# One expert register loaded per step, between the products, and four kept results, in a two-layer kernel with mixture-of-experts gates on one core

## The chip, the cores and the metric

The kernel runs on one core of one Trainium2 chip. Its time is the device time of one execution, in microseconds. The trace shows the core's engines: PE (TensorE, with its weight loads listed as PEld), DVE (VectorE), ACT (ScalarE), POOL (GpSimd) and SP (SyncE). Each engine has a sequencer that runs its program in order; waits on semaphores, register operations and register loads are the sequencer's own work, and its rows carry a "q" behind the engine's name.

## The reference, cut to what matters

Two layers are applied to `x` of 16 x 512 tokens with 128 numbers each. In each layer an attention result is multiplied by the silu of a mixture-of-experts result, and the product is added to `x`. The part in question is the mixture: each token belongs to one of 8 experts, and its expert has a hidden layer of 512.

```python
# layer 0; layer 1 has relu, its own weights, and a softmax gate on the result
_, topk_idx = jax.lax.top_k(logits, TOP_K)
e_star = jnp.max(topk_idx, axis=-1)
for i in range(NUM_EXPERTS):
    h = jax.nn.gelu(flat_x @ w1[i] + b1[i], approximate=False)
    y = h @ w2[i] + b2[i]
    out = jnp.where((e_star == i)[:, None], y, out)
...
xn = _layernorm(x, axis=-1)
s = _L0_attn_ref(xn, ...)
g = _silu(_L0_ffn_ref(xn, ...))
x = x + s * g
```

## The kernel before

Each layer normalises `x`, finds each token's expert, runs its attention, and then runs an expert stage. The routing sorts the tokens by expert into tiles of 256 (`TS`), so that each tile has one expert only; there are 39 tiles (`MT`), some with padding. POOL scatters the rows of the tokens into the sorted order (L410), and DVE writes the number of each tile's expert into `tile_expert`, a row of 40 whole numbers in SBUF (L922). The stages follow one another: the next layer, or the output, begins when the last result of the expert stage is stored.

The expert stage works through the 39 tiles in steps, and every engine has its own program for it, with waits on semaphores between them. All engines' `experts` functions have the same frame: some steps written out, a hardware loop (`Fori`) over the middle, and the rest written out. For PE and DVE a loop body has 12 steps (`TURN`): steps 0 to 11 are written out, two iterations run steps 12 to 35, and steps 36 to 38 follow. ACT has a body of eight steps.

- SP loads a tile's rows, transposed, into one of six buffers (`xgt`, L316), and the tokens' numbers (`ids`, L318), which waits until the store of six steps before has landed.
- PE does `up` for tile s, twelve products of 256 columns into two PSUM banks (each of the three products of a float32-like product is one line, L1153 to L1155), and then `down` for tile s-1, twenty-four products of 128 columns. `up` waits for the tile's load and, for each half, for `h_lo` of two steps before, because the banks are used by turns. `down` waits for `h_lo` of its own tile and for the sum of the step before it (`y_v`).
- ACT applies the activation with the expert's bias to four quarters of the hidden layer (L621), and rounds its second half to float16 (L628).
- DVE rounds the first half (L1077), subtracts the rounded from the exact halves (L1079, L1081; these give `h_lo`), and then adds the expert's bias `b2` to the result of the tile before and puts it into `y_sb` (L1087, function `of_sum`). `y_sb` has two buffers, used by turns, in the tile `prob`; `of_sum` waits until the store of the result of two steps before has landed (semaphores `st0` to `st5`).
- POOL stores each result by two indirect DMAs of 128 rows each (L421), into the tokens' own order.

PE, ACT and DVE must know a tile's expert to address its weights and biases. `experts_of` (L251 to L258) loads several numbers of `tile_expert` into the registers of one engine by one instruction (its rows have line L255). PE loads 12 at its first steps, 13 at the head of each iteration (the steps' own and the one before), and 4 behind the loop. DVE loads 11, 12 and 4, and ACT 8, 8 (three times) and 7. Behind a load the engine's sequencer goes on when all its registers are there. A step on PE is this:

```python
def step(s, j, r, e, at):

    if within(s, MT):
        up(s, j, r, e[at + 1])
    if within(s - 1, MT):
        down(s - 1, r - 1, e[at])
```

Of the kernel before, what the change touches and what calls it, by code (L numbers as in the profile page):

```python
# [5 lines left out]
P = 128  # L6
# [31 lines left out]
def build(nc, x_d, wq_d, wk_d, wv_d, gate_w, gate_b, ew1, eb1, ew2, eb2, wqkv_d, router_w, router_b,  # L38
# [6 lines left out]
    NT = NB * K  # L45
# [25 lines left out]
    with ExitStack() as ctx:  # L71
# [83 lines left out]
        y_sb = prob[:, :, 0:2 * D].rearrange("p s (t d) -> p s t d", t=2)  # L155
# [95 lines left out]
        def experts_of(engine, first, n):  # L251

            src = (tile_expert[0:1, first:first + n] if isinstance(first, int)
                   else tile_expert[0:1, bass.ds(first, n)])
# [3 lines left out]
            return [bass.ds(value, 1) for value in values]  # L258
# [98 lines left out]
        def _(pool):  # L357
# [55 lines left out]
            def experts(l):  # L413

                S = L[l]
                for s in range(MT):
# [20 lines left out]
        def _(act):  # L437
# [173 lines left out]
            def experts(l):  # L611
                S = L[l]

                def step(u, r, e):

                    for g in range(2):
                        act.wait_ge(S["up"], 2 * u + g + 1)
                        past(act, S["h_lo"], 2 * u - 1 + g)
                        for c in range(2):
# [4 lines left out]
                                         bias=b1[:, l, e, n:n + 1].rearrange("p o c -> p (o c)")).then_inc(S["h"], 1)  # L624

# [3 lines left out]
                                 ACT.Copy).then_inc(S["h_hi"], 1)  # L629
                nc.scalar.preload_act_table_set("gelu_and_others" if l == 0 else "silu_and_others")  # L630
                act.wait_ge(s_prep, 7)
                act.wait_ge(S["routed"], 4)
                e = experts_of(act, 0, 8)
                for u in range(8):
                    step(u, u % 4, e[u])
# [4 lines left out]
                last = MT // 8 * 8  # L640
                e = experts_of(act, last, MT - last)
                for u in range(last, MT):
                    step(u, u % 4, e[u - last])
# [28 lines left out]
        def _(dve):  # L672
# [396 lines left out]
            def experts(l):  # L1069
# [29 lines left out]
                e = experts_of(dve, 0, TURN - 1)  # L1099
                for s in range(1, TURN):  # L1100
                    step(s, 0, s, e[s - 1])
# [5 lines left out]
                e = experts_of(dve, last - 1, MT - last + 1)  # L1107
# [306 lines left out]
```

## Time and profile before

| | us |
|---|---|
| median of three runs | 720.07 |
| lowest and highest of the three | 716.83, 720.42 |
| the profiled execution, own time | 716.48 |
| its span, first to last instruction | 714.7 |
| first expert stage, first to last product | 217.6 to 344.8 |
| second expert stage, first to last product | 552.3 to 676.8 |
| busy over the span: DVE, ACT, PE, POOL | 530.0, 511.8, 497.6, 327.2 |

The profiled execution is one run by itself. Times within it are counted from its span's start. The busy time of an engine counts instructions that do work; the register, wait and branch instructions of its sequencer aren't in it. An entry in brackets behind an instruction of the timeline says how long its engine had been idle before it, and what released it; "issue" means that nothing that the profile shows was waited for.

### The profile page before, as it was taken

The numbers are of one execution on the slowest core, as the hardware profiler recorded it, in microseconds if no ns is written. First come the engines' busy times: TensorE is split into PE (matmuls) and PEld (weight loads), VectorE is DVE, ScalarE is ACT, GpSimd is POOL, SyncE is SP. The second block draws the span as 40 slices with busy tenths as digits, with TensorE's granted clock in tenths as the row PEclk, the third lists the DMA queues.
The fourth block names the chain that finished last, engine by engine and source line by source line (L and its number), as shares of the span: only waits on it lengthen the run. The fifth ranks groups of instructions, "written<-read, shape, count | busy, mean of one in ns | idle before, by whom it ended". The sixth has DMA issues, their size and how long they took to land.

```text
span 714.7 us, 18067 instructions
## 1 busy us (share of the span) xinstructions
PE 497.6 (70%) x5427; PEld 408.3 (57%) x5428; DVE 530.0 (74%) x1216; ACT 511.8 (72%) x1145; POOL 327.2 (46%) x338
## 2 busy tenths in 40 slices
PE   1247889999997989899201364777777989989700
PEld 0135666777776878798201351545445878879600
DVE  3866979999984767577259858799998776767648
ACT  3995777888886767577358864699997766767535
POOL 2600000777761767576400320777750466667710
PEclk9999999999998999999755565799999999999955
DMA  8997000233313334333370270222223243433289
GB/s 223 341 279 174 1 1 1 65 116 108 107 49 62 86 74 85 69 81 75 96 202 0 30 91 15 81 83 92 92 66 60 48 77 77 82 74 85 48 207 262
DMA packets 134521, 69.08 MB, mean 97 GB/s; under 512 B 79194, under 2 KB 126368, under 8 KB 134464
## 3 DMA queue, kind: packets, MB, share of 16 engines
q1 hardware_dynamic: 114624, 47.28, 27.2%
q0 software_dynamic: 19840, 21.07, 12.5%
q8 instruction: 32, 0.52, 0.3%
q14 instruction: 25, 0.20, 0.1%
HBM read 30.93 MB, written 33.18 MB: 90 GB/s over the span
## 4 chain that ended last, share of the span: by engine, by line
DVE 26%; PE 17%; POOL 17%; issue 16%; ACT 11%; DMA 7%; SPq 2%; DVEq 2%; POOLq 0%; ACTq 0%
POOL sorted_rows L410 9%; POOL experts_y L421 7%; PE bank L1153 6%; PE bank L1154 5%; PE bank L1155 5%; DMA experts_y<-prob,ids 4%; ACT tv L465 3%; DVE ss L996 3%; ACT slots L474 3%; DMA w<-experts_y 2%; DVE stats L729 2%; SPq L333 1%; DVE w L1120 1%; DVE x_sb L1127 1%; DVE pt L975 1%
## 5 line engine op out<-in xcount | busy, mean ns | idle before, releaser
L421 POOL DMA_INDIRECT experts_y<-prob,ids x156 | 167.7, 1075 | 120.2 <-DVE prob L1087 76.3
L410 POOL DMA_INDIRECT sorted_rows<-xn,pos x128 | 133.6, 1044 | 160.6 <-DVE pos L915 122.2
L621 ACT ACTIVATE pt<-bank,b 128x256 f32<-128x256 f32 x312 | 122.7, 474 | 70.7 <-PE bank L1155 52.4
L1153 PE MATMUL bank<-w,h 128*128 x624 | 120.5, 221 | 4.8 <-DVE h L1081 4.7
L1154 PE MATMUL bank<-w,h 128*128 x624 | 118.1, 221 | 0.0
L1155 PE MATMUL bank<-w,h 128*128 x624 | 118.1, 221 | 0.0
L1153 PE MATMUL bank<-xgt,w 128*128 128x256 f16 x312 | 86.5, 277 | 17.5 <-issue 7.0
L1155 PE MATMUL bank<-xgt,w 128*128 128x256 f16 x312 | 86.7, 278 | 0.0
L1154 PE MATMUL bank<-xgt,w 128*128 128x256 f16 x312 | 86.7, 278 | 0.0
L1153 PEld LDWEIGHTS bank<-w,h 128*128 128x128 f16 x624 | 61.5, 99 | 14.0 <-issue 11.9
L1077 DVE CAST h<-pt 128x512 f16<-128x512 f32 x78 | 35.1, 450 | 41.9 <-ACT pt L621 41.1
L1178 PE MATMUL bank<-ident,xn 128*128 128x128 f16 x256 | 28.4, 310 | 53.8 <-DVE xn L778 53.8
L1081 DVE TENSOR_TENSOR h<-pt,h 128x512 f16<-128x512 f32 x78 | 54.0, 692 | 15.7 <-ACT h L628 13.7
L1154 PEld LDWEIGHTS bank<-w,h 128*128 128x128 f16 x624 | 61.3, 98 | 5.1 <-issue 0.3
L1155 PEld LDWEIGHTS bank<-w,h 128*128 128x128 f16 x624 | 61.4, 98 | 0.0
L1178 PEld LDWEIGHTS bank<-ident,xn 128*128 128x128 f16 x256 | 26.4, 147 | 54.5 <-DVE xn L778 54.5
L1079 DVE TENSOR_TENSOR h<-pt,h 128x512 f16<-128x512 f32 x78 | 54.6, 700 | 2.7
L628 ACT ACTIVATE h<-pt 128x512 f16<-128x512 f32 x78 | 49.2, 630 | 4.2
L1087 DVE TENSOR_TENSOR prob<-bank,b 128x256 f32<-128x256 f32 x78 | 32.8, 421 | 24.4 <-DMA experts_y<-prob,ids 23.9
L1153 PE MATMUL bank<-tv,pt 128*128 128x128 f16 x256 | 46.4, 220 | 6.1 <-DVE pt L975 5.4
L975 DVE TENSOR_TENSOR pt<-bank,pt 128x512 f16<-128x512 f32 x64 | 43.7, 682 | 7.6 <-ACT pt L544 6.7
L953 DVE TENSOR_REDUCE nmax<-bank 128x1 f32<-128x512 f32 x64 | 44.0, 687 | 6.1 <-PE bank L1155 4.8
(197 smaller groups left out, 1456.1 us busy)
## 6 DMA issues: line engine op xcount, KB each, us to landing
sorted_rows<-slots SPq DMA_DIRECT2D x2, 5031.0 KB, 31.4
w<-experts_y SPq DMA_DIRECT2D x16, 512.0 KB, 7.2
x_sb<-in_L_attn_x SPq DMA_DIRECT2D x8, 512.0 KB, 7.0
h<-in_L_ffn_w SPq DMA_DIRECT2D x16, 256.0 KB
h<-in_L_ffn_W SPq DMA_DIRECT2D x16, 256.0 KB, 2.8
out<-x_sb SPq DMA_DIRECT2D x16, 256.0 KB, 3.4
experts_y<-prob,ids POOLq DMA_INDIRECT x156, 2.5
w<-in_L_ffn_w POOLq DMA_DIRECT2D x16, 128.0 KB, 24.1
```

What stands on the lines that cost most here:

```text
L410: g.indirect_dma_start(rows_d[l][:, :], bass.IndirectOffsetOnAxis(pos[:, t:t + 1], 0), xn16[:, t, :], None).then_inc(L[l][f"scat{t % 4}"], 16)
L421: g.indirect_dma_start(y_d[l][:, :], bass.IndirectOffsetOnAxis(ids[:, r, t:t + 1], 0), y_sb[:, s % 2, t, :], None, bounds_check=NT * P - 1 ...
L621: a.activation(h32[:, g, c * TS:c * TS + TS], bank[:, 2 + 2 * (r % 2) + g, c * TS:c * TS + TS], ACT.Gelu if l == 0 else ACT.Relu, bias=b1[ ...
L628: a.activation(h16[:, r % 2, 0, 2:4, :].rearrange("p c n -> p (c n)"), h32[:, 1, :], ACT.Copy).then_inc(S["h_hi"], 1)
L953: v.tensor_reduce(nmax[:, q:q + 1], bank[:, q, :], AX.X, ALU.max, negate=True).then_inc(S["rmax"], 1)
L975: v.tensor_tensor(pt16[:, q % 2, 1, :, :], bank[:, 4 + q % 2, :].rearrange("p (k n) -> p k n", k=K), pt16[:, q % 2, 0, :, :], ALU.subtract ...
L1079: v.tensor_tensor(lo[:, 0, :], h32[:, 0, :], hi[:, 0, :], ALU.subtract).then_inc(S["h_lo"], 1)
L1081: v.tensor_tensor(lo[:, 1, :], h32[:, 1, :], hi[:, 1, :], ALU.subtract).then_inc(S["h_lo"], 1)
L1153: pe.matmul(out, left(0), right(0), start=start, stop=False)
L1154: pe.matmul(out, left(0), right(1), start=False, stop=False)
L1155: return pe.matmul(out, left(1), right(0), start=False, stop=stop)
L1178: m = pe.transpose(dst[:, h, k, :], hl[:, i * K + k, h, :], ident16[:])
```

## The change

Three things are changed in the expert stages of both layers. First, `experts_of` becomes `expert_of`, which loads one number into one register. Second, each engine loads one register per step. PE loads the expert of the next step after `up` and before `down` of the present one; ACT loads it after its four activations and before the rounding of the second half; DVE loads the one for its sum ahead of the step's first instruction. At the head of an iteration PE loads two registers, one after the other, and ACT one. ACT's loop gets a body of twelve steps, as the others have. Third, `y_sb` has four buffers and not two: the view covers all of `prob`, the sum waits for the store of four steps before, and POOL reads buffer s % 4.

```diff
-        y_sb = prob[:, :, 0:2 * D].rearrange("p s (t d) -> p s t d", t=2)
+        y_sb = prob[:, :, :].rearrange("p a n -> p (a n)").rearrange("p (s t d) -> p s t d", t=2, d=D)
...
-        def experts_of(engine, first, n):
+        def expert_of(engine, s):
...
-            return [bass.ds(value, 1) for value in values]
+            return bass.ds(values[0], 1)
...
-                                             y_sb[:, s % 2, t, :], None, bounds_check=NT * P - 1,
+                                             y_sb[:, s % 4, t, :], None, bounds_check=NT * P - 1,
...
+                    following = expert_of(act, u + 1) if more else None
 
                     past(act, S["down"], u - 1)
                     act.wait_ge(S["h"], 4 * u + 4)
...
-                with act.Fori(1, MT // 8) as j:
-                    e = experts_of(act, 8 * j, 8)
-                    for r in range(8):
-                        step(8 * j + r, r % 4, e[r])
+                with act.Fori(1, MT // TURN) as j:
+                    e = expert_of(act, TURN * j)
+                    for r in range(TURN):
+                        e = step(TURN * j + r, r, e, r < TURN - 1)
...
-                    past(dve, S[f"st{(r - 2) % RING}"], 32 * (2 * j + (r - 2) // RING + 1))
-                    v.tensor_tensor(y_sb[:, r % 2, :, :],
+                    past(dve, S[f"st{(r - 4) % RING}"], 32 * (2 * j + (r - 4) // RING + 1))
+                    v.tensor_tensor(y_sb[:, r % 4, :, :],
...
-                    e = experts_of(dve, TURN * j - 1, TURN)
                     for r in range(TURN):
-                        step(TURN * j + r, j, r, e[r])
+                        step(TURN * j + r, j, r, expert_of(dve, TURN * j + r - 1))
...
-                def step(s, j, r, e, at):
-
+                def step(s, j, r, before, e, more):
+
+                    following = None
                     if within(s, MT):
-                        up(s, j, r, e[at + 1])
+                        up(s, j, r, e)
+                        following = expert_of(pe, s + 1) if more else None
                     if within(s - 1, MT):
-                        down(s - 1, r - 1, e[at])
+                        down(s - 1, r - 1, before)
+                    return e, following
...
-                    e = experts_of(pe, TURN * j - 1, TURN + 1)
+                    before, e = expert_of(pe, TURN * j - 1), expert_of(pe, TURN * j)
                     for r in range(TURN):
-                        step(TURN * j + r, j, r, e, r)
+                        before, e = step(TURN * j + r, j, r, before, e, r < TURN - 1)
```

## Rows read from the trace of the kernel before

**Rows 1.** Stretches of both expert stages: length, busy by engine (instructions), clock, DMA share, GB/s

```profile
core 0: us, PE busy (x) PEld busy (x) DVE busy (x) ACT busy (x) POOL busy (x), PEclk, DMA share, GB/s
217.60:344.80 127.20, 116.76 (x1404) 102.95 (x1404) 84.78 (x155) 87.28 (x196) 80.10 (x75) 0.96 0.36 74
552.30:676.80 124.50, 114.51 (x1405) 101.93 (x1404) 86.86 (x158) 85.92 (x196) 80.65 (x75) 0.99 0.34 70
```

**Rows 2.** Timeline, first products of `up` at PE's loop heads, the next steps, a tail

```profile
start us, us, engine line op out<-in xcount [idle before <-releaser]
257.98 0.28 PE L1153 MATMUL bank<-xgt,w 128*128 128x256 f16 x1 [3.25 <-issue]
261.04 0.27 PE L1153 MATMUL bank<-xgt,w 128*128 128x256 f16 x1
...
333.32 0.28 PE L1153 MATMUL bank<-xgt,w 128*128 128x256 f16 x1 [0.76 <-DVE h L1079]
...
589.80 0.28 PE L1153 MATMUL bank<-xgt,w 128*128 128x256 f16 x1 [3.04 <-DVE h L1081]
594.10 0.27 PE L1153 MATMUL bank<-xgt,w 128*128 128x256 f16 x1
```

**Rows 3.** Register loads (L255): nanoseconds min/median/max, first and last start

```profile
L255 PEldq TENSOR_LOAD <-tile_expert x8: 857/2118/3378, 215.0 to 664.0; - x8
L255 PEldq TENSOR_LOAD <-tile_expert x1: 3378/3378/3378, 254.2 to 254.2; - x1
L255 PEldq TENSOR_LOAD <-tile_expert x1: 3127/3127/3127, 626.5 to 626.5; - x1
L255 PEldq TENSOR_LOAD <-tile_expert x1: 1108/1108/1108, 331.9 to 331.9; - x1
L255 PEldq TENSOR_LOAD <-tile_expert x1: 1019/1019/1019, 664.0 to 664.0; - x1
L255 ACTq TENSOR_LOAD <-tile_expert x10: 549/575/987, 215.9 to 652.9; - x10
```

**Rows 4.** An ordinary pair of steps on PE: timeline, then sequencer rows of the waits

```profile
306.61 0.27 PE L1153 MATMUL bank<-xgt,w 128*128 128x256 f16 x1
307.92 0.22 PE L1153 MATMUL bank<-w,h 128*128 x1
309.28 0.27 PE L1153 MATMUL bank<-xgt,w 128*128 128x256 f16 x1
310.71 0.22 PE L1153 MATMUL bank<-w,h 128*128 x1
312.31 0.27 PE L1153 MATMUL bank<-xgt,w 128*128 128x256 f16 x1
...
L19 PEldq EVENT_SEMAPHORE  x1: 51/51/51, 307.2 to 307.2; - x1
L1153 PEldq ALU_OP  x1: 32/32/32, 307.6 to 307.6; - x1
L19 PEldq EVENT_SEMAPHORE  x1: 51/51/51, 309.9 to 309.9; - x1
```

**Rows 5.** A stretch behind the second stage's first loop head, columns as in rows 1

```profile
592.00:594.00 2.00, 2.00 (x22) 2.00 (x21) 1.28 (x3) 1.47 (x3) 1.42 (x2) 0.52 0.18 33
```

**Rows 6.** Waits (us in total, times, longest), and a late `down` in the timeline

```profile
DVE prob L1087 <- DMA experts_y<-prob,ids: 23.9, 27, 2.5
...
625.06 0.22 PE L1153 MATMUL bank<-w,h 128*128 x1 [0.70 <-DVE h L1081]
```

**Rows 7.** Timeline of ACT and DVE in that pair of steps

```profile
307.63 1.57 ACT L621 ACTIVATE pt<-bank,b 128x256 f32<-128x256 f32 x4 [0.80 <-DVE h L1081]
308.50 0.43 DVE L1077 CAST h<-pt 128x512 f16<-128x512 f32 x1 [0.61 <-ACT pt L621]
```

**Rows 8.** POOL's stores: all of the first stage, then two beside DVE's subtraction

```profile
L421 POOL DMA_INDIRECT experts_y<-prob,ids x78: 981/986/1423, 227.7 to 348.0; - x78
...
231.07 1.41 POOL L421 DMA_INDIRECT experts_y<-prob,ids  x1 [1.08 <-DVE prob L1087]
231.86 0.69 DVE L1081 TENSOR_TENSOR h<-pt,h 128x512 f16<-128x512 f32 x1 [0.23 <-ACT h L628]
232.78 0.98 POOL L421 DMA_INDIRECT experts_y<-prob,ids  x1 [0.30 <-issue]
```

More of the change, by code:

```diff
@@ L249, in unit_rows @@
             return src.rearrange("o (k p) d -> p (o k) d", p=P)
-        def experts_of(engine, first, n):
-            src = (tile_expert[0:1, first:first + n] if isinstance(first, int)
-                   else tile_expert[0:1, bass.ds(first, n)])
+        def expert_of(engine, s):
+            src = tile_expert[0:1, s:s + 1] if isinstance(s, int) else tile_expert[0:1, bass.ds(s, 1)]
             _, values = nc.values_load_multi_w_load_instructions(
@@ L612, in experts, with step @@
                 S = L[l]
-                def step(u, r, e):
+                def step(u, r, e, more):
                     for g in range(2):
@@ L632, in experts @@
                 act.wait_ge(S["routed"], 4)
-                e = experts_of(act, 0, 8)
-                for u in range(8):
-                    step(u, u % 4, e[u])
-                with act.Fori(1, MT // 8) as j:
-                    e = experts_of(act, 8 * j, 8)
-                    for r in range(8):
-                        step(8 * j + r, r % 4, e[r])
-                last = MT // 8 * 8
-                e = experts_of(act, last, MT - last)
+                e = expert_of(act, 0)
+                for u in range(TURN):
+                    e = step(u, u, e, u < TURN - 1)
+                with act.Fori(1, MT // TURN) as j:
+                    e = expert_of(act, TURN * j)
+                    for r in range(TURN):
+                        e = step(TURN * j + r, r, e, r < TURN - 1)
+                last = MT // TURN * TURN
+                e = expert_of(act, last)
                 for u in range(last, MT):
-                    step(u, u % 4, e[u - last])
+                    e = step(u, u - last, e, u < MT - 1)
             def final():
@@ L1098, in experts @@
                 step(0, 0, 0, None)
-                e = experts_of(dve, 0, TURN - 1)
                 for s in range(1, TURN):
-                    step(s, 0, s, e[s - 1])
+                    step(s, 0, s, expert_of(dve, s - 1))
                 with dve.Fori(1, MT // TURN) as j:
-                    e = experts_of(dve, TURN * j - 1, TURN)
                     for r in range(TURN):
-                        step(TURN * j + r, j, r, e[r])
+                        step(TURN * j + r, j, r, expert_of(dve, TURN * j + r - 1))
                 last = MT // TURN * TURN
-                e = experts_of(dve, last - 1, MT - last + 1)
                 for s in range(last, MT + 1):
-                    step(s, MT // TURN, s - last, e[s - last])
+                    step(s, MT // TURN, s - last, expert_of(dve, s - 1))
             def final():
@@ L1360, in down @@
                     m.then_inc(S["down"], 1)
[L1362 removed]
+                def step(s, j, r, before, e, more):
+                    following = None
                     if within(s, MT):
[L1365 removed]
+                        up(s, j, r, e)
+                        following = expert_of(pe, s + 1) if more else None
                     if within(s - 1, MT):
[L1367 removed]
+                        down(s - 1, r - 1, before)
+                    return e, following
                 pe.wait_ge(S["routed"], 4)
                 pe.wait_ge(S["w_lo"], 2 * E)
[L1372 removed]
+                before, e = None, expert_of(pe, 0)
                 for s in range(TURN):
[L1374 removed]
+                    before, e = step(s, 0, s, before, e, s < TURN - 1)
                 with pe.Fori(1, MT // TURN) as j:
[L1376 removed]
+                    before, e = expert_of(pe, TURN * j - 1), expert_of(pe, TURN * j)
                     for r in range(TURN):
[L1378 removed]
+                        before, e = step(TURN * j + r, j, r, before, e, r < TURN - 1)
                 last = MT // TURN * TURN
[L1380 removed]
+                before, e = expert_of(pe, last - 1), expert_of(pe, last)
                 for s in range(last, MT + 1):
[L1382 removed]
+                    before, e = step(s, MT // TURN, s - last, before, e, s < MT - 1)
             norm_stage(0)
```

5 lines of the change are left out of this document (1 added, 4 removed).

## The prediction

> **What bounds the kernel now.** I began with the page, as one does: over its span no engine is busy for more than three quarters. A share over the whole span says little here, since the change touches only the two expert stages, so I cut them out with a table by stretches. From its first to its last product the first one lasts 127.2 us, of which PE is busy 116.8; the second lasts 124.5, of which 114.5 [rows 1]. DVE, ACT and POOL have each between 80 and 87 us of work in there. PE is thus the engine that sets the pace, and the 20.4 us in which it stands still, with what its clock loses after some of them, are what a change of order can win.
>
> Next I read the timeline at the four places where PE stands longest: the heads of its loop of twelve steps, two in each stage. It waits between 3.04 and 3.25 us there, 12.5 in all; the longest and the shortest are shown [rows 2]. In that time its sequencer runs one instruction, the load of 13 registers from `tile_expert` (L255): 3.378, 3.202, 3.273 and 3.127 us, of which the ends are shown [rows 3]. The load that starts at 254.2 ends at 257.6, and the first product comes at 257.98. So about 0.36 us pass from the load to the product, with three address operations in between: 0.12 each.
>
> Last I read one ordinary pair of steps, where PE and its sequencer stand side by side. `up` starts at 306.61, `down` at 307.92, the next `up` at 309.28, its `down` at 310.71, and the third `up` at 312.31 [rows 4]. So the steps last 2.67 and 3.03 us, and they go on in turn like this. In the quick one the sequencer comes to the waits of `down` at 307.2 and is released at 307.6, before the array is through with `up`; in the slow one it comes at 309.9, and the first product stands at 310.71, after the array ran dry. What it waits for is `h_lo`, DVE's last result of the step before. And a `down` that starts without a lead of the sequencer lasts 1.60 us (310.71 to 312.31) and not 1.36 (307.92 to 309.28).
>
> **The change, part by part.**
>
> *Price of a load of one register.* No row shows one. The load's time grows with its registers: 13 take 3.245 on average, 4 take 1.108 and 1.019 [rows 3], so one more costs (3.245 - 1.064) / 9 = 0.24, and one alone 1.064 - 3 x 0.24 = 0.34. ACT's loads of eight take 0.549 at least and 0.575 in the middle of its ten [rows 3], so eight can be cheaper than four, and the count alone doesn't settle it. The ends: 0.24 from below, 0.857 (the shortest that PE has, twelve registers) from above, with ACT's 0.549 between. I take 0.34, since it follows from PE's own loads, the engine on which it counts. With its address operation, 0.12, a load costs the sequencer 0.46.
>
> *Loop heads of PE.* Two loads of one register replace one of 13: 2 x 0.34 + 0.12 = 0.80 against 3.245, saved 2.4 at each of four heads: **-9.6**. At two of the heads, one in each stage (589.80 is the one shown), the row names DVE's `h`, L1081, as the last to come [rows 2]: its sum L1087 had waited up to 2.5 us for a store of two steps before [rows 6], and PE's next `up` needs the `h_lo` that stood behind it. There the load alone would win little; the four buffers must take that wait away too, and I expect it, as the store of four steps before had some 5.7 us more, two steps, to land.
>
> *The clock.* Behind the same two heads the step lasts 4.30, as from 589.80 to 594.10, against 3.06 (257.98 to 261.04) behind a head where the clock stayed [rows 2]. Between 592 and 594 the granted clock is 0.52, nearly all of it at the level of 1.2 GHz [rows 5], after some 3 us without a product. Behind the tail's 0.76 us of idleness [rows 2] products go on at the full level, so with under 1 us at the heads it should not fall: 2 x 1.24 = **-2.5**, or nothing if it falls all the same.
>
> *Tails.* Behind the loop a load of four (1.108, 1.019 [rows 3]) becomes two of one, 0.80: **-0.5** for both stages.
>
> *Four result buffers.* DVE's sum waited for a store 27 times, 23.9 us in all [rows 6]. Most of it PE never saw, as DVE waits for ACT anyway right behind (0.61 before L1077 [rows 7]). Where it reached PE outside the heads, `down` started late, at two places; the longer is the 0.70 at 625.06 [rows 6]. With the wait gone, ACT's results are next. I take **-1.2** for both; the ends are nothing, and 6.5, which is all of PE's 20.4 that isn't at the heads (12.5) and the tails (1.4).
>
> *The loads between the products.* On PE 35 per stage, 70 in all, stand between `up` and the waits of `down`; queued behind each are 24 products, and DVE's sum and POOL's store behind these. In the slow step they lie in a wait of 0.7 and cost nothing. In the quick step 0.35 is free and 0.46 wanted: 0.1 of the sequencer's lead is used up, the array still has work until 307.92, and `down` runs with less lead. Between nothing and the 0.24 that a `down` without a lead costs, I take 0.06, as what lengthens the quick step shortens the wait of the next: 35 x 0.06 = **+2.0**.
>
> *The loads on ACT and DVE.* ACT's sequencer issues its load while four activations, 1.57 us, stand queued ahead of it, and each step ACT waits 0.80 for PE [rows 7]; DVE's is issued behind the queued sum (0.42) and ahead of L1077, which waits 0.61 for ACT. Cost nothing; were the cover gone, 0.46 a step would enter the chain from `up` over ACT and DVE to `h_lo`, some 32 us in all. The old loads of these engines at their loop heads lay beside PE's and give nothing of their own. No DMA is issued elsewhere or in another order; SP and POOL keep their queues.
>
> Sum: -9.6 - 2.5 - 0.5 - 1.2 + 2.0 = **-11.8**. Against the profiled execution, 716.48, that is 704.7. This execution lies 3.6 us under the median of the three runs, 720.07, so for the median I say **708.3**.
>
> **The rivals.**
>
> *The single load costs as much as ACT's eight (0.549).* With the address 0.67: in each step the sequencer comes 0.3 late, the lead is gone, and both steps last about 3.0 in place of a mean of 2.85: 70 x 0.15 = +10.5. The heads then win only 3.245 - 1.22 = 2.0 each, -8.0; clock and buffers stay, -3.7; the tails lose 0.3. Net -1: about **719**. For it speaks that no row is shorter than 0.549. In with this goes the case that the change doesn't do what it says, because entering the loop body, and not the load, takes the 3 us. Against that, ACT's loop heads have the same branch and a load of 0.55.
>
> *Slower: the load has a floor near PE's own shortest, 0.857.* Then 0.98 stands between `up` and `down` in each step; from 307.2 the first product of `down` comes at about 308.3 in place of 307.92, and `down` lasts 0.24 more: 3.3 a step, 70 x 0.45 = +31.5. Heads -1.4 x 4, clock and buffers -3.7, tails +1.5: net +24, **744**. It begins to decide at a load of about 0.55, where wins and losses cancel as above. Against it stand ACT's rows.
>
> *POOL becomes the bound.* 75 stores are busy for 80.10 us [rows 1], 1.07 each, and 0.30 lies between one and the next [rows 8]: 2.74 a step, close to PE's. From the first to the last its 78 stores of a stage span 121.3 us (227.7 to 348.0, and 0.98 for the last). A store that spans DVE's subtraction L1081 takes 1.41 and not 0.98, ending when L1081 does [rows 8]. If a DVE that never pauses does that to one store of each step, POOL needs 0.98 + 1.41 + 0.6 = 3.0 a step, 117 a stage, and the win ends at 4.3 a stage: -8.6, **711.5**. The Trainium skill, "SBUF — State Buffer", section "SBUF: two separate sides", states such a rule: a VectorE operation with two SBUF inputs and a GpSimd operation exclude each other for the whole instruction. By that rule the stores get longer as DVE gets denser; the trace's 1.41 beside 0.98 agrees with it.
>
> **How the numbers follow.** Forecast 0.58, POOL as the bound 0.10, load at ACT's price or no effect 0.18, slower 0.14. A measurement of this kernel can tell about 0.5%, 3.6 us, from no change. Faster by more: the first two, 0.68; within: 0.18; slower: 0.14. The range reaches down to the forecast with every unknown at its better end (loads between the products at nothing, -2.0; buffers at 6.5, -5.3; a load at 0.24, -1.2 over heads and tails): -20, **700**. Upward it takes in the second case, and 2 us for the distance between runs of one kernel: **721**. Only the slow case stays out.
>
> **What would show it.** Idle stretches under 1 us at PE's loop heads, no stretch at half the clock behind them, single loads of 0.34 on PE, a mean step still near 2.85, no wait of L1087 for a store. The forecast is wrong if single loads on PE take 0.55 or more, or if every `down` lasts 1.6.

## The result, and the profile after

| | before | after | ratio, 95% interval |
|---|---|---|---|
| median, us | 719.79 | 710.69 | 0.987 [0.983, 0.991] |
| the profiled execution, own time | 716.48 | 710.74 | |
| its span | 714.7 | 709.0 | |

Both kernels were timed again beside each other here. The change makes the kernel faster by 9.1 us, 1.3%. In a later row of runs the same two kernels stood at 720.44 and 707.94, ratio 0.983 [0.980, 0.987]. In the kernel after, the code is shifted by a few lines: the load is L254, PE's products are L1151 to L1153, DVE's steps L1078, L1080, L1082 and the sum L1088, ACT's activation L620, POOL's store L420.

The table by stretches of the kernel after: both expert stages, then a stretch behind the second stage's first loop head. The columns are those of [rows 1].

```profile
217.50:339.60 122.10, 116.64 (x1404) 102.32 (x1404) 84.68 (x155) 87.30 (x196) 82.18 (x75) 0.97 0.38 77
551.40:671.20 119.80, 115.00 (x1406) 101.31 (x1405) 86.84 (x158) 86.13 (x196) 81.85 (x75) 1.00 0.35 73
588.60:590.60 2.00, 2.00 (x28) 1.78 (x28) 1.92 (x3) 1.37 (x4) 1.41 (x2) 1.00 0.50 105
```

Against [rows 1] the stages are shorter by 5.1 and 4.7 us, with the same PE work in them (116.64 for 116.76, 115.00 for 114.51): idle time went, not work. Behind the loop head the granted clock is 1.00, where [rows 5] had 0.52.

The timeline of the kernel after on PE: a loop head of the first stage, the tail, a loop head of the second stage, and an ordinary pair of steps (first products of `up` and `down`).

```profile
255.38 0.28 PE L1151 MATMUL bank<-xgt,w 128*128 128x256 f16 x1 [0.58 <-DVE h L1080]
257.18 0.23 PE L1151 MATMUL bank<-w,h 128*128 x1 [0.32 <-issue]
258.90 0.27 PE L1151 MATMUL bank<-xgt,w 128*128 128x256 f16 x1
...
304.58 0.27 PE L1151 MATMUL bank<-xgt,w 128*128 128x256 f16 x1
305.89 0.22 PE L1151 MATMUL bank<-w,h 128*128 x1
307.39 0.27 PE L1151 MATMUL bank<-xgt,w 128*128 128x256 f16 x1
308.70 0.22 PE L1151 MATMUL bank<-w,h 128*128 x1
310.27 0.27 PE L1151 MATMUL bank<-xgt,w 128*128 128x256 f16 x1
...
328.07 0.28 PE L1151 MATMUL bank<-xgt,w 128*128 128x256 f16 x1 [0.46 <-DVE h L1080]
...
586.72 0.28 PE L1151 MATMUL bank<-xgt,w 128*128 128x256 f16 x1 [0.76 <-DVE h L1080]
590.21 0.27 PE L1151 MATMUL bank<-xgt,w 128*128 128x256 f16 x1
```

Where PE stood for 3.25 and 3.04 us [rows 2], it stands for 0.58 and 0.76. But the step behind the head, 255.38 to 258.90, lasts 3.52, and it lasted 3.06 before (257.98 to 261.04 in [rows 2]): its `down` comes 0.32 late, put down to "issue". The ordinary steps have changed their shape too: 2.81 and 2.88 in place of 2.67 and 3.03 in turn [rows 4].

The register loads of the kernel after by engine (nanoseconds min/median/max), and PE's sequencer in the step that begins at 304.58, between `up` and `down`.

```profile
L254 PEldq TENSOR_LOAD <-tile_expert x84: 296/302/494, 215.0 to 663.2; - x84
L254 ACTq TENSOR_LOAD <-tile_expert x78: 273/278/498, 215.9 to 664.6; - x78
L254 DVEq TENSOR_LOAD <-tile_expert x78: 301/318/553, 221.1 to 669.0; - x78
...
L254 PEldq FUSED_REGOPS  x1: 46/46/46, 305.1 to 305.1; - x1
L254 PEldq TENSOR_LOAD <-tile_expert x1: 298/298/298, 305.2 to 305.2; - x1
L1351 PEldq ALU_OP  x1: 32/32/32, 305.5 to 305.5; - x1
L19 PEldq EVENT_SEMAPHORE  x1: 51/51/51, 305.6 to 305.6; - x1
```

A load of one register takes 0.30 us on PE, where the 13 took 3.1 to 3.4 [rows 3]. In the loop a register operation goes ahead of it. The sequencer comes to the wait of `down` at 305.6 and finds it fulfilled; the array still gets its product in time, at 305.89, but there is no lead left: this `down` lasts 1.50 (305.89 to 307.39), the next 1.57. The sequencer waits for nothing in such a step, where before it stood for 0.35 and 0.69 in a pair, from its rows at 307.2 and 309.9 in [rows 4] on. In the loops it now sets the pace.

What DVE's sum waits for in the kernel after (us in total, times, longest):

```profile
DVE prob L1088 <- PE bank L1153: 3.4, 2, 1.7
```

The 27 waits for a store [rows 6] are gone; two waits for PE are left. The timeline of ACT and DVE in that pair of steps, kernel after:

```profile
305.61 1.57 ACT L620 ACTIVATE pt<-bank,b 128x256 f32<-128x256 f32 x4 [0.65 <-PE bank L1153]
306.48 0.67 DVE L1078 CAST h<-pt 128x512 f16<-128x512 f32 x1 [0.46 <-ACT pt L620]
```

ACT and DVE still wait in each step, ACT for PE and DVE for ACT, somewhat less than in [rows 7].

The timeline of POOL and DVE in one step of the kernel after:

```profile
312.55 0.98 POOL L420 DMA_INDIRECT experts_y<-prob,ids  x1 [0.31 <-issue]
313.83 1.28 POOL L420 DMA_INDIRECT experts_y<-prob,ids  x1 [0.30 <-issue]
315.43 0.98 POOL L420 DMA_INDIRECT experts_y<-prob,ids  x1 [0.31 <-issue]
...
312.63 0.69 DVE L1080 TENSOR_TENSOR h<-pt,h 128x512 f16<-128x512 f32 x1
313.57 0.69 DVE L1082 TENSOR_TENSOR h<-pt,h 128x512 f16<-128x512 f32 x1 [0.24 <-ACT h L628]
314.18 0.42 DVE L1088 TENSOR_TENSOR prob<-bank,b 128x256 f32<-128x256 f32 x1
```

The row of POOL's sequencer in two steps there, the end of its wait for the sum (nanoseconds, first and last start):

```profile
L418 POOLq EVENT_SEMAPHORE  x2: 17/17/17, 314.6 to 317.6; - x2
```

POOL looks busy without a pause, as its gaps are 0.31 and 0.30. Its sequencer tells more: it waited for the sum, which ended at 314.60, and was released at once, at 314.6. So PE and DVE lead and POOL follows. In 41 of the 48 loop steps of both stages the first store starts 0.83 to 0.87 behind the sum, so it doesn't fall further behind either.

**What the stages won, and where.** The four pairs of steps at the heads, from the `up` before a head to the second `up` behind it, took 40.4 us in the timeline of before and 29.3 in that of after: -11.1. The tails are 0.2 shorter. All other steps together are 1.6 longer, although no sum waits for a store any more. That makes -9.8 in the two stages (251.5 to 241.6, counted to the start of the last product). The span is only 5.7 shorter, since the stretch between the stages, which the change doesn't touch, grew by 4.3. These are the rows of that stretch, columns as in [rows 1], for the kernel before, the kernel after, and the kernel after in a second profile (experiment `after_again`):

```profile
344.70:552.32 207.62, 104.54 (x839) 76.31 (x836) 161.76 (x441) 155.07 (x334) 78.74 (x84) 0.77 0.33 78
```

```profile
339.57:551.46 211.89, 108.59 (x839) 79.66 (x836) 162.26 (x441) 155.24 (x334) 78.12 (x84) 0.73 0.32 76
```

```profile
338.01:546.40 208.39, 105.90 (x838) 78.01 (x836) 161.85 (x441) 155.27 (x334) 78.78 (x84) 0.76 0.34 78
```

The instructions and their DVE and ACT time are the same; the granted clock and the length go together (0.77, 0.73, 0.76). A second profile of the kernel before has 209.2. So this stretch differs by up to 4 us from one execution to another, and the 4.3 is no steady effect of the change: the second profile of after has stages of 119.8 and 119.7 us and a span of 704.2. Its first stage is 2.2 shorter than in the first profile because of steps 0 and 1, which took 8.4 us there and 6.3 here; around them the granted clock is at its lower level, 1.2 GHz, for 6.8 and 3.4 us. Where kernels are compared below by "the steps from 2 on", these two are left out in each stage: from the first product of step 2 to the end of the last, both stages together take 237.9 and 239.1 in the two profiles of before, and 228.0 and 227.9 in those of after.

### The profile page after: what moved, and what is told of

Same layout as the page of the kernel before. It is cut to its first block, busy times and chain, and to the rows that moved or that the text cites. A ratio compares the mean times of both kernels' runs of the same rounds, so it can differ in the third digit from the quotient of the medians.

```text
span 709.0 us, 18405 instructions
## 1 busy us (share of the span) xinstructions
PE 501.9 (71%) x5427; PEld 410.1 (58%) x5428; DVE 530.3 (75%) x1216; ACT 512.3 (72%) x1145; POOL 330.0 (47%) x338
## 4 chain that ended last, share of the span: by engine, by line
PE 32%; DVE 25%; ACT 13%; issue 11%; POOL 11%; DMA 4%; SPq 2%; DVEq 1%; POOLq 0%; ACTq 0%
PE bank L1152 11%; PE bank L1151 10%; POOL sorted_rows L409 10%; PE bank L1153 9%; ACT tv L464 3%; ACT slots L473 3%; DVE ss L997 2%; DMA w<-experts_y 2%; DVE stats L730 2%; POOL experts_y L420 1%; ACT pt L620 1%; SPq L332 1%; DVE w L1118 1%; DVE x_sb L1125 1%; DVE pt L976 1%
## 5 line engine op out<-in xcount | busy, mean ns | idle before, releaser
L420 POOL DMA_INDIRECT experts_y<-prob,ids x156 | 171.1, 1097 | 111.5 <-DVE prob L1088 66.7
L620 ACT ACTIVATE pt<-bank,b 128x256 f32<-128x256 f32 x312 | 122.8, 475 | 60.8 <-PE bank L1153 41.5
L1151 PE MATMUL bank<-w,h 128*128 x624 | 121.8, 219 | 4.4 <-DVE h L1082 3.1
L1153 PE MATMUL bank<-w,h 128*128 x624 | 119.0, 219 | 0.0
L1151 PE MATMUL bank<-xgt,w 128*128 128x256 f16 x312 | 85.7, 275 | 7.6 <-DMA ids<-sorted_rows 3.8
L1153 PE MATMUL bank<-xgt,w 128*128 128x256 f16 x312 | 85.8, 275 | 0.0
L1152 PE MATMUL bank<-xgt,w 128*128 128x256 f16 x312 | 85.8, 275 | 0.0
L1078 DVE CAST h<-pt 128x512 f16<-128x512 f32 x78 | 36.0, 461 | 51.9 <-ACT pt L620 51.9
L1151 PEld LDWEIGHTS bank<-w,h 128*128 128x128 f16 x624 | 60.7, 97 | 14.5 <-issue 11.4
L1082 DVE TENSOR_TENSOR h<-pt,h 128x512 f16<-128x512 f32 x78 | 54.0, 692 | 15.8 <-ACT h L628 14.6
L1152 PEld LDWEIGHTS bank<-w,h 128*128 128x128 f16 x624 | 60.6, 97 | 6.5 <-issue 0.2
L1153 PEld LDWEIGHTS bank<-w,h 128*128 128x128 f16 x624 | 60.8, 97 | 0.0
L1080 DVE TENSOR_TENSOR h<-pt,h 128x512 f16<-128x512 f32 x78 | 55.1, 706 | 2.7
L1151 PE MATMUL bank<-tv,pt 128*128 128x128 f16 x256 | 46.4, 220 | 6.1 <-DVE pt L976 5.4
L515 ACT ACTIVATE prob<-bank,nmax 128x512 f32<-128x512 f32 x64 | 43.7, 682 | 5.4 <-DVE nmax L954 4.9
```

Source lines behind the costliest of these rows:

```text
L620: a.activation(h32[:, g, c * TS:c * TS + TS], bank[:, 2 + 2 * (r % 2) + g, c * TS:c * TS + TS], ACT.Gelu if l == 0 else ACT.Relu, bias=b1[ ...
L1080: v.tensor_tensor(lo[:, 0, :], h32[:, 0, :], hi[:, 0, :], ALU.subtract).then_inc(S["h_lo"], 1)
L1082: v.tensor_tensor(lo[:, 1, :], h32[:, 1, :], hi[:, 1, :], ALU.subtract).then_inc(S["h_lo"], 1)
L1151: pe.matmul(out, left(0), right(0), start=start, stop=False)
L1152: pe.matmul(out, left(0), right(1), start=False, stop=False)
L1153: return pe.matmul(out, left(1), right(0), start=False, stop=stop)
```

## The experiments

Medians, each beside the kernel before in its own row of runs (719.8 to 720.6); what "aligned" is, its experiment tells:

| loads | two buffers | four buffers |
|---|---|---|
| as before | 720.5 (before) | 718.2 |
| one register per step | 715.7 | 707.9 and 710.7 (after) |
| 13 at a time, aligned | 708.5 | 702.9 |

### The two halves of the change

`loads_only`: the kernel after with two buffers.

```diff
-                    past(dve, S[f"st{(r - 4) % RING}"], 32 * (2 * j + (r - 4) // RING + 1))
-                    v.tensor_tensor(y_sb[:, r % 4, :, :],
+                    past(dve, S[f"st{(r - 2) % RING}"], 32 * (2 * j + (r - 2) // RING + 1))
+                    v.tensor_tensor(y_sb[:, r % 2, :, :],
```

> The changed kernel with two result buffers in place of four, so the loads of single registers alone. Theory: the loads shorten PE's loop heads, but at two of the four heads DVE comes late because of its wait for a store, and there the idle stretch and the half clock behind it stay. About half of the gain is left: 4 to 6 us under the kernel before, about 714 to 716. Rival, the loads carry the whole gain: 8 to 10 us under it, about 710, and the four heads look as in the changed kernel.

Measured: 715.73, ratio 0.992 [0.989, 0.995]. `buffers_only`: the kernel before with the four buffers, the same lines the other way round.

> The kernel before with four result buffers and nothing else. Theory: the sum on DVE waits for no store any more, but each of PE's four loop heads still costs the load of 13 registers, 3.1 to 3.4 us, and the clock can still fall behind it. 1 to 3 us under the kernel before. Rival, the buffers carry the gain: 8 us or more under it, with PE's heads shorter than 2 us.

Measured: 718.22, ratio 0.998 [0.996, 1.001]: no difference that can be told.

In `loads_only`, the loop head of the second stage that answers to 589.80 in [rows 2], timeline of PE, first products of `up`:

```profile
587.84 0.27 PE L1151 MATMUL bank<-xgt,w 128*128 128x256 f16 x1
...
591.53 0.28 PE L1151 MATMUL bank<-xgt,w 128*128 128x256 f16 x1 [0.48 <-issue]
...
595.05 0.27 PE L1151 MATMUL bank<-xgt,w 128*128 128x256 f16 x1
```

The waits of the sum in `loads_only` (us in total, times, longest):

```profile
DVE prob L1088 <- DMA experts_y<-prob,ids: 31.8, 36, 3.1
```

The loads alone shorten all four heads, this one too, where the row of before named DVE: its two steps take 7.2 (587.84 to 595.05) and took 10.6. PE stands for 0.48 to 0.81 at the four heads, at a granted clock of 1.00. So the time fell where the theory had it, but not for the theory's reason. The pairs at the four heads sum to 30.4, nearly the 29.3 of the kernel after. But the sum now waits 36 times for a store, 31.8 us, and the 40 ordinary loop steps, 2.93 on average in the kernel after, take 3.02.

While PE stood 3 us at each head, the stores had time to land; without these pauses they are late within the loop. The places of the waits fit that in part: of the sums for tiles 12 to 14 and 24 to 26, the first ones behind the heads, none and one waited in the two profiles of before, and five do here. But the loops had 16 and 20 such waits before, for 24 here, so it may also be that PE feels them now because its sequencer has no lead left.

So the buffers are worth little with the old loads (2.3, within what a measurement can tell) and 5.0 to 7.8 with the new ones. The steps from 2 on say the same: 237.7 in `buffers_only`, which is 0.3 and 1.5 less than in the two profiles of before, and 233.5 in `loads_only`, 5.5 more than in the kernel after. The two edits of this change belong together. In `buffers_only` the 13-register loads still take 3.2 to 3.35 us, and the heads stay.

### The price of a load within a step

`pe_twice`: a second load on PE in each step of the kernel after, its value used by nothing.

> The changed kernel, with each load that PE does between the products done twice (the second one's value isn't used). Theory: in the loop's steps PE's sequencer has no time left and sets the pace, so a further load costs its whole 0.3 and an address operation of 0.1: 44 x 0.4 = 17 to 18 us over both stages, and in the 26 written-out steps 0 to 0.2 each, so 17 to 23 us over the changed kernel, and the loop's steps last 3.25 to 3.4. Rival, the sequencer's lead still covers a load: under 5 us, with steps near 2.9.

Measured: 708.04, ratio 0.983 [0.977, 0.989], but the trace holds 84 loads on PE, as many as the kernel after: an unused load is not built. It says nothing on the price, and is one more run of the kernel after, in the same row as `loads_only` (715.73). So the next one uses both values.

`pe_two_used`: `up` addresses its weights by one load and `down` by another.

```diff
                         up(s, j, r, e)
                         following = expert_of(pe, s + 1) if more else None
+                        again = expert_of(pe, s)
                     if within(s - 1, MT):
                         down(s - 1, r - 1, before)
-                    return e, following
+                    return again, following
```

> The changed kernel, but on PE each step loads the expert twice, by two loads of one register: up uses the first, down of the following step the second. Nothing else differs; the loop has some 44 such extra loads over both stages, the written-out steps about 30. Theory 1, the sequencer sets the pace in the loop: every extra load of 0.30 us in the loop lengthens its step by the whole 0.30, 13 us, and the written-out steps, which still alternate, by half or less of that: 722 to 728, mean loop step 3.2 to 3.3 in place of 2.9 to 3.0. Rival, as the prediction had it: the sequencer has lead enough that a load costs 0.06 on average: 711 + 70 x 0.06 = 715, mean loop step below 3.05.

Measured: 731.36, ratio 1.016 [1.013, 1.020], slower than the kernel before, and 23.4 over the kernel after beside it. Its loads on PE (as above, nanoseconds min/median/max):

```profile
L254 PEldq TENSOR_LOAD <-tile_expert x156: 297/306/489, 214.8 to 686.8; - x156
```

A stretch of its second loop iteration (columns as in [rows 1]):

```profile
300.00:335.70 35.70, 33.21 (x384) 27.43 (x384) 22.68 (x42) 23.83 (x55) 20.78 (x22) 1.00 0.33 71
```

Three steps of that stretch, timeline of PE, first products of `up` and `down`:

```profile
302.42 0.27 PE L1151 MATMUL bank<-xgt,w 128*128 128x256 f16 x1
304.09 0.23 PE L1151 MATMUL bank<-w,h 128*128 x1 [0.20 <-issue]
305.75 0.27 PE L1151 MATMUL bank<-xgt,w 128*128 128x256 f16 x1
307.49 0.23 PE L1151 MATMUL bank<-w,h 128*128 x1 [0.27 <-issue]
309.16 0.27 PE L1151 MATMUL bank<-xgt,w 128*128 128x256 f16 x1
```

At a full clock (1.00) the steps last 3.33 and 3.41. Over the four loop iterations of both stages the mean step grows by 0.44 to 0.47. That is more than the 0.30 of the load: with the register operation ahead and the gap behind, as in the sequencer's rows of the kernel after (from 305.07 to 305.53), a load takes the sequencer 0.46, and the loop steps grow by all of it. The written-out steps, with no such operation, grow by 0.21 and 0.24. So the second load in a loop costs its full price. The first cost 0.06: the 40 loop steps take 2.93 with it, and 2.87 in `buffers_only`, which has four buffers too and no loads within. In the pair of [rows 4] the sequencer stood for 0.35 and 0.69 behind the waits of `down`, where 0.06 is the gap behind a wait that is fulfilled. What was to spare is (0.29 + 0.63) / 2 = 0.46 a step: it pays for one load and no more.

`actdve_two_used`: ACT and DVE load twice in each step and use both values; DVE's index becomes half the sum of its two.

```diff
-                    following = expert_of(act, u + 1) if more else None
+                    following = (expert_of(act, u + 1), expert_of(act, u + 1)) if more else None
...
-                                    b2[:, e, :].to_broadcast([P, 2, D]), ALU.add).then_inc(S["y_v"], 1)
+                                    b2[:, bass.ds((e[0] + e[1]) // 2, 1), :].to_broadcast([P, 2, D]), ALU.add).then_inc(S["y_v"], 1)
```

> The changed kernel with the loads of ACT and DVE doubled in every step and both values used: ACT's first two quarters take their bias by the first, the last two by the second; DVE's sum takes half the sum of its two values, which adds two register operations. PE is as in the changed kernel. Theory, as in the prediction: these loads lie beside queued work and cost nothing; within 2 us of the changed kernel's 710.7. Rival: there is no cover, and 0.3 (ACT) and 0.3 to 0.5 (DVE) of each step enter the chain from up over h_lo to down: 72 x 0.6, up to 43 us, 730 to 754; if DVE alone, 0.4 x 72 = 29, about 740.

Measured: 708.36, ratio 0.983 [0.980, 0.987]; the kernel after beside it, 707.94. The cover is there: doubled, these loads cost nothing that can be told.

`pe_only`: the kernel after, but ACT and DVE keep their old loads of 8 and 12 registers.

> The changed kernel with the loads of ACT and DVE as they were before (8 and 12 registers at a time at their loops' heads, some 0.58 and 2.9 us); PE has its single loads and there are four result buffers. Theory, as the prediction had it: the old loads of ACT and DVE lay beside PE's work and to change them gives nothing: 708 to 710, PE's loop heads 3.8 + 3.5 as in the changed kernel. Rival: with PE's own load short, DVE's 2.9 us at its loop head is the next to be late; the wait for h_lo that it delays stands ahead of PE's second up and down behind the head, and each of the four heads grows by 1 to 1.5: 712 to 716, heads 3.8 + 4.5 or more.

Measured: 708.77, ratio 0.986 [0.982, 0.990]. DVE's loads in `pe_only`:

```profile
L255 DVEq TENSOR_LOAD <-tile_expert x8: 1048/2192/3068, 221.6 to 656.0; - x8
```

Its timeline of PE, the first product behind the first loop head:

```profile
254.33 0.28 PE L1156 MATMUL bank<-xgt,w 128*128 128x256 f16 x1 [0.57 <-DVE h L1082]
```

DVE still spends up to 3.07 us on a load, and PE stands for 0.57, as in the kernel after. The rival shows in a small way, though. At the second head of each stage DVE's load makes it late, and the second step behind the head lasts 3.41 and 3.49, where it lasts 2.87 in the kernel after. The timeline of DVE and of PE there, in the first stage:

```profile
294.96 0.43 DVE L1080 CAST h<-pt 128x512 f16<-128x512 f32 x1 [2.97 <-ACT pt L624]
...
296.85 0.22 PE L1156 MATMUL bank<-w,h 128*128 x1 [0.33 <-DVE h L1084]
```

Of the change, PE's loads and the buffers do nearly all the work. The edits on ACT and DVE give nothing that the medians tell; in the steps from 2 on they give 1.6 (229.6 in `pe_only`, 228.0 in the kernel after).

`after_again` and `before_again`, unedited, for second profiles:

> The changed kernel once more, unedited, beside the other kernels of this row of runs. It tells how far one profile of it differs from another: the two expert stages should be 122 and 120 us again. The stretch between the two stages, which no edit touches, was 207.6 us in the profile of before and 211.9 in the first profile of after. If the change itself causes that, it is 211 to 212 again; if it is chance, it lies anywhere from 207 to 212.

> The kernel before once more, unedited, for a second profile. If the stretch between the two stages differs by chance from execution to execution, it need not be the 207.6 us of the first profile but lies anywhere from 207 to 212; the stages, heads and loads should repeat: 127 and 124 us, heads of 6 to 7 us, loads of 3.1 to 3.4 us.

Measured: 707.94 and 718.95. The stretches between the stages, 208.4 and 209.2, are told above; the heads repeat within 0.1 us in the kernel after, and the loads of 13 take 3.2 to 3.3 in the kernel before.

### What makes a load of 13 slow

The rows of before don't grow evenly with the count: eight registers took 0.55 on ACT and four took 1.02 and 1.11 on PE [rows 3]. ACT's eights begin at a multiple of eight, while PE's 13 and 4 begin at places 11, 23 and 35. `aligned`: the kernel before with four buffers, and every tile number stored one place further on, so that PE's and DVE's loads begin at 12, 24 and 36, a multiple of 16 bytes. ACT's begin there too, with one register more.

```diff
-    MTP = MT + 1
+    MTP = MT + 2
...
-            src = (tile_expert[0:1, first:first + n] if isinstance(first, int)
-                   else tile_expert[0:1, bass.ds(first, n)])
+            src = (tile_expert[0:1, first + 1:first + 1 + n] if isinstance(first, int)
+                   else tile_expert[0:1, bass.ds(first + 1, n)])
```

> The kernel before with four result buffers and its loads of many registers at the loop heads, but the row of experts is kept one place later, so that PE's and DVE's loads start at a multiple of 16 bytes (element 12 j in place of 12 j - 1; ACT loads nine and drops the first). Theory: a load is paid by the access, and an aligned access brings four registers; then 13 registers take four accesses, about 1.05 us in place of 3.25, and the tail's four take one, about 0.3. The heads become as short as in the changed kernel, and the steps carry no loads: 12 to 14 us under the kernel before, 2 to 4 under the changed one. Rival, a load is paid by the register, 0.24 each: 3.1 us or more at each head, and the time of the run with buffers alone.

Measured: 702.87, ratio 0.976 [0.972, 0.980]. The loads of `aligned`:

```profile
L255 PEldq TENSOR_LOAD <-tile_expert x8: 348/1116/1298, 214.9 to 651.1; - x8
L255 ACTq TENSOR_LOAD <-tile_expert x10: 562/783/989, 215.8 to 640.2; - x10
L255 DVEq TENSOR_LOAD <-tile_expert x8: 355/882/1092, 221.5 to 652.5; - x8
```

PE's four loads of 13 at the loop heads take 1.10 to 1.14 in place of 3.13 to 3.38, its loads of four 0.35 and 0.47 in place of 1.02 and 1.11; DVE's of 12 0.86 to 0.95, where they took 2.8 to 3.0. The number of registers is the same, so the place where a load begins sets its price. From a multiple of 16 bytes the price goes by fours, as the theory had it: 4 registers take 0.35, ACT's 8 in the kernel before 0.55 to 0.59 (its very first 0.77), DVE's 12 0.86 to 0.95. What is left over behind the fours costs as much for each register as a four: ACT's 9 take 0.78 here, and PE's 13 the 1.12. In the kernel before this stood in ACT's last load, of 7 registers from place 32, which is dearer than its eights:

```profile
L255 ACTq TENSOR_LOAD <-tile_expert x1: 987/987/987, 320.8 to 320.8; - x1
```

One four and three single registers make four accesses of about 0.25. Off the multiple each register costs that much: 3.245 / 13 = 0.25, 1.064 / 4 = 0.27. The runs have no other places off the multiple than 11, 23 and 35, each three past a multiple of four. The Trainium skill, "Runtime: NRT & Kernel Launch", section "Instruction fetch mechanics", puts a register load at about 200 ns a register even in bulk, for registers that come from HBM. Here they come from SBUF: the loads of before lie near that (3.245 / 13 = 0.25), the aligned ones at less than half of it (1.12 / 13 = 0.09).

`aligned_2buf`: the same with two buffers.

> The kernel before with its loads of many registers, their start shifted to a multiple of 16 bytes, and with two result buffers; it differs from the kernel with 13 aligned registers and four buffers (702.9) by the buffers alone. Theory: with long heads the buffers are worth nothing much (718.2 against 720.5), with short heads DVE's sum comes to the store's wait before the store has landed, and they are worth the 5 us that lie between the changed kernel (710.7) and the same with two buffers (715.7): 707 to 709. Rival: the buffers pay in the changed kernel only because its single loads have used up the sequencer's lead, so that a late sum is seen at once; here, with the lead kept, two buffers cost 2 us or less: 703 to 705.

Measured: 708.47, ratio 0.983 [0.980, 0.987]. By the medians the buffers are worth 5.6 here. In the profiles only 1.5 of it lies in the expert stages (239.1 against 237.6), and 3.2 in the stretch between them, which differs by chance. In the steps from 2 on it is 3.1 (227.1 against 224.0). That lies between the theory's 5 and the rival's 2: more than with the old loads, and less than the 5.5 with the single ones, where the sequencer has no lead left. So the short heads and the used-up lead both seem to make the buffers worth having, which is argued from these sums and not shown.

### A version that takes both

`groups`: as `aligned`, but PE loads four registers at a time, one load at the loop's head and one behind `up` in steps 2, 6 and 10 (the last brings one register).

```diff
+                    if r % 4 == 2 and r + 1 < TURN and r < 12:
+                        n = min(4, TURN - 1 - r)
+                        e += experts_of(pe, s + 1, n)
...
-                    e = experts_of(pe, TURN * j - 1, TURN + 1)
+                    e = experts_of(pe, TURN * j - 1, 4)
```

> The kernel before with four result buffers and with the tiles' numbers shifted one place, so that loads of several registers start at a multiple of 16 bytes; and on PE four registers are loaded at a time, one load at the loop's head and three within the body (behind up of steps 2, 6 and 10), in place of 13 at the head. Theory: an aligned load of four takes 0.35, so each head wins 1.12 - 0.35 = 0.77 against the kernel with 13 aligned (702.9), 3.1 in all, and the 12 loads within loop bodies, 6 in the written-out steps, cost 0.1 each or less as only every fourth step has one: 700 to 702. Rival: each load within a body costs its whole 0.35, 18 x 0.35 = 6.3, and the head's gain is used up: 705 to 707.

Measured: 701.41, ratio 0.974 [0.971, 0.977]. The loads of `groups` on PE:

```profile
L255 PEldq TENSOR_LOAD <-tile_expert x26: 310/334/522, 215.0 to 646.6; - x26
```

Its timeline of PE, first products of `up` at the first loop head:

```profile
249.90 0.27 PE L1153 MATMUL bank<-xgt,w 128*128 128x256 f16 x1
...
252.90 0.28 PE L1153 MATMUL bank<-xgt,w 128*128 128x256 f16 x1
...
255.97 0.27 PE L1153 MATMUL bank<-xgt,w 128*128 128x256 f16 x1
```

The head is hardly to be seen: steps of 3.00 and 3.07. The pairs at the four heads take 24.7, 4.4 less than in `aligned` (29.1), and the stages 116.3 and 116.0 us. It beats both kernels of this case; from `aligned`, 702.87 in another row of runs, its median can't be told apart, but the steps from 2 on take 220.6 in place of 224.0. Its heads have the branch into the loop body as before, so the 3 us of before were the load, not the branch.

## Why the prediction held, and where it did not

The forecast of 708.3 lies 2.4 under the first median of the kernel after and 0.4 over the second; the time is within the range, and faster by more than 0.5%. Step by step:

- **Loop heads and clock, -9.6 and -2.5: right in mechanism, -11.1 together.** PE's idle time fell to 0.58 to 0.91, and no stretch at half the clock is left behind a head. The first head won 2.7 at its first step, and lost 0.46 in the step behind (3.52 for 3.06). At the four heads together the first steps won 10.6 and the clock 2.5, and the steps behind lost 1.9, a term that the prediction didn't have: there the step's own load finds a sequencer without a lead.
- **Price of one register, 0.34: 0.30 measured; in part luck.** I let the time grow by 0.24 a register, from loads of 4 and of 13. Both began off a multiple of 16 bytes, where each register is paid for by itself; begun on one, four cost as much as one, as `aligned` shows. ACT's eights at 0.55 showed it in the kernel before, and so did PE's twelve from place 0 at 0.857, which I took for an upper end. The extrapolation came out near the truth because both loads happened to begin off the multiple.
- **Loads between the products, +2.0 at 0.06 each: 0.06 in the loops (2.87 to 2.93), 0.02 in the written-out steps.** The size was right for one load, but the picture of 0.1 taken from the lead was not. I had named as a sign of being wrong that every `down` lasts 1.6, and in the loops that came: all 40 last 1.50 to 1.67, where in `buffers_only` 14 are under 1.5. The whole lead was used up, and the step grew by only 0.06 because a load, 0.46, happened to be as long as what the two steps had to spare on average. `pe_two_used` shows the other side, as the next load costs 0.46. The slower rival was thus right in its mechanism and wrong in its price: it wants a load of 0.86; no run has one, but two of 0.30 made the kernel slower (731.4).
- **Four buffers, -1.2: mis-sized.** With the old loads they give 2.3 by the medians, not clear of noise, and with the single ones 5.0 to 7.8. The sentence that the load alone would win little at two heads, and that the buffers must take DVE's wait away there, failed: `loads_only` shortens all four heads. The buffers are needed elsewhere, mostly in the loop steps (3.02 without them, 2.93 with them). The sum stayed near all the same, because with four buffers these new waits never arise.
- **Tails, -0.5: -0.2.** The first step won 0.48 (the mean of both stages), but the next lost 0.37 to its own load.
- **ACT and DVE, 0: right**, by `actdve_two_used` and `pe_only`.
- **Load at ACT's 0.549, or no effect, 719: out**, as the load takes 0.30 and the heads are short.
- **POOL as the bound, 711.5: out.** In the kernel after POOL waits for the sum, and in `groups` it stores at a step of 2.89 in the loops, where the rival wanted 3.0. The long stores have a smaller cause than I took: the first store of a step, 312.55 to 313.53, has the whole of a subtraction beside it (312.63 to 313.32) and takes 0.98; the second, at 313.83, begins while one runs, and takes 1.28. In the kernel after 62 of the 78 first stores have at least 0.6 us of a subtraction beside them, and 44 of these take no more than 1.05. By the rule of the Trainium skill that I cited ("SBUF — State Buffer", "SBUF: two separate sides") the two would exclude each other for the whole instruction; the trace agrees at most for a subtraction that lies across the start or the end of a store: across the start alone 46 of 51 stores of the kernel after take more than 1.05, while the 29 with a whole subtraction within them, and none across either end, take 0.98 to 1.11.

Against the profiled 716.48 the sum said -11.8; the first profile shows -5.7 and the second -10.6 (705.90), most of the distance between these two from the stretch between the stages and the first stage's steps 0 and 1. The terms for all steps that are neither heads nor tails, +2.0 and -1.2, summed to +0.8, and the stages show +1.6. In the steps from 2 on the stages win 9.9 to 11.2 by the two profiles of each kernel.

What stays open: why the first loop iteration is slower than the second in the kernel after (2.98 and 2.99 against 2.86 and 2.89; in `aligned`, with no loads in the body, 2.88 against 2.85 and 2.86). In it some loads take up to 0.49, and the sequencer's rows have gaps of up to 0.27; no run tells what these come from.

## What to carry to other kernels

An instruction of a sequencer is free only as far as its lead over its engine goes: read that lead from the waits, and count every register operation against it (here one load fitted and a second cost all its 0.46). Before splitting a slow load of many registers, look where it begins: a start at a multiple of 16 bytes made 13 registers cheaper by two thirds, which won more than splitting the load. And when a pause is removed, ask who used it to catch up; here the places of the waits speak in part for the stores, and the buffers that were worth too little to measure before the change were worth about 5 us or more with it.

## What the runs showed of the hardware

- A load of 13 registers at a loop head takes 3.1 to 3.4 us from places 11 and 23, off a multiple of 16 bytes, and 1.10 to 1.24 from a multiple (`aligned`, `aligned_2buf`); four take 1.00 to 1.13 and 0.33 to 0.52; one takes about 0.30 wherever it begins (in the middle 0.28 on ACT, 0.32 on DVE). From the multiple 7 registers take 0.98 to 0.99 and 8 take 0.55 to 0.59 in the kernel before, the first load left out. The Trainium skill, "DMA: Bandwidth & Descriptors", section "Latency and other measured facts", puts the floor of such a load at about 600 ns; the 84 loads on PE, 296 ns at the least and 302 in the middle, lie at half of that.
- An indirect store of 128 rows takes 0.98 us, and up to 1.49 (in the kernel before) with a DVE subtraction across its start or end; one that lies wholly within it adds at most 0.13 in the kernel after.
- In the loops a register operation of PE's sequencer takes 0.11 to 0.12 from one to the next, and a load of one register with its operation 0.46.
- The stretch between the stages, with the same instructions, took between 207.6 and 211.9 us in the profiles of this case, at a mean granted clock of 0.77 and 0.73 in these two.
